# Order of work at the start, in the routing tables and at the end of a transformer layer with routed experts

### Which function is being tuned?

```
x = x + attention(layernorm(x))        # x: 8 x 512 x 256
  k, q, v = einsum(W_K, x), einsum(W_Q, x), einsum(W_V, x)     # 16 heads of 64
  out = W_O @ (softmax(causal(k q) / 8) v)
x = x + experts(layernorm(x))
  gates = softmax(xt @ gate_w); topk_g, topk_i = top_k(gates, 2)
  tok_w = topk_g.sum(-1); sel[n, e] = e in topk_i[n]
  h = gelu(xt @ w1[e] + b1[e]); y = h @ w2[e] + b2[e]
  out[n] = tok_w[n] * sum over e of sel[n, e] * y[e, n]
```

### Which lines change?

At the start the first Q goes into a PSUM bank of its own, the first weights are split ahead of the first transposes' low parts, the copy of K between partition halves is issued before the last weights' load, and the V products of the first sequence stand behind the first head's scores. The places of routed tokens come from three products instead of eight, with running sums over tiles made by four small VectorE steps ahead of them. ScalarE and VectorE take finished units earlier within a head. The block tables, made in one piece at head 8 of the last sequence, are cut into six parts at heads 5 to 10; the arithmetic is the same. After the attention the last head's transposes and outputs stand ahead of the first block's product. In the last stage sums of gathered rows are placed later, and those of the sixth sequence come after the dense sequences' results, tile by tile, with its store in two halves.

```
     HEAD, GATES, COMPARE, SELECT, SLOTS, WEIGHTS = range(6)
-    STEPS = {True: (2, 3, 1, 4, 6, 2), False: (2, 3, 1, 4, 0, 2)}
+    STEPS = {True: (2, 3, 1, 8, 6, 2), False: (2, 3, 1, 4, 0, 2)}
...
+        def tiles_chosen(r):
+            return rank_space(r)[:, 512:512 + NT * NE].rearrange("p (t e) -> p t e", t=NT)
+
         kq_bank = bank("kq_bank")
         aux_bank = bank("aux_bank")
         sc_bank = [bank(f"sc_bank{i}") for i in range(3)]
         pt_bank = [bank(f"pt_bank{i}") for i in range(2)]
         z_bank = bank("z_bank")
         start_bank = end_bank = [aux_bank, z_bank]
+
+        q_bank = [pt_bank[0] if pair == 0 else kq_bank for pair in range(NPAIR * NB)]
         up_bank = [kq_bank, pt_bank[0]]
...
         d_got = [sem(f"d_got{i}") for i in range(2)]
+        d_last = [sem(f"d_last{t}") for t in range(NT)]
         got_sum, got_used = sem("got_sum"), sem("got_used")
...
-        COMBINE_AT = {(0, 3): 0, (0, 6): 1, (1, 0): 2, (1, 3): 3, (1, 6): 4, (1, 7): 5}
+        COMBINE_AT = {(0, 4): 0, (0, 7): 1, (1, 2): 2, (1, 5): 3, (1, 7): 4}
+
+        TABLES_IN = (5, 6, 7, 8, 9, 10)
...
                          x[1].rearrange("(t p) d -> p t d", p=P)).then_inc(d_x1, 16)
+            def duplicate(pair):
+
+                sp.wait_ge(kq_lo, 2 * pair + 1)
+                need(sp, d_dup, 32 * pair)
+                for head, (src, dst) in enumerate(((0, 64), (64, 0))):
+                    sp.dma_start(k_dup[dst:dst + 64, pair % 2, head, :, :].bitcast(F32),
+                                 k_dup[src:src + 64, pair % 2, head, :, :].bitcast(F32)).then_inc(d_dup, 16)
+
+            duplicate(0)
             sp.wait_ge(w_lo, 2)
...
             sp.dma_start(gate_raw[:, :, :], gate_w.rearrange("(c p) e -> p c e", p=P)).then_inc(d_small, 16)
-
-            def duplicate(pair):
-
-                sp.wait_ge(kq_lo, 2 * pair + 1)
-                need(sp, d_dup, 32 * pair)
-                for head, (src, dst) in enumerate(((0, 64), (64, 0))):
-                    sp.dma_start(k_dup[dst:dst + 64, pair % 2, head, :, :].bitcast(F32),
-                                 k_dup[src:src + 64, pair % 2, head, :, :].bitcast(F32)).then_inc(d_dup, 16)
-
-            duplicate(0)
             duplicate(1)
...
-            for b in range(NS):
+            for b in range(NS - 1):
                 if b == 3:
...
             store_result(NS + 1)
-            sp.wait_ge(d_out, 16 * NB)
+            for u in range(2):
+                sp.wait_ge(got_used, NS + u)
+                sp.dma_start(out[NS - 1][u * 2 * P:(u + 1) * 2 * P, :].rearrange("(t p) d -> p t d", p=P),
+                             x_tiles(NS - 1, 2 * u, 2).rearrange("p (t d) -> p t d", t=2)).then_inc(d_out, 16)
+            sp.wait_ge(d_out, 16 * (NB + 1))
...
                                                 bass.IndirectOffsetOnAxis(ap=index[:, r, t, k:k + 1], axis=0))\
-                            .then_inc(d_got[r % 2], 16)
+                            .then_inc(d_last[t] if r == NS - 1 else d_got[r % 2], 16)
...
                     r = slice(64 * head, 64 * head + 64)
-                    last = act.activation(q_stk[r, pair % 2, head, :], kq_bank[r, :], ACT.Copy)
+                    last = act.activation(q_stk[r, pair % 2, head, :], q_bank[pair][r, :], ACT.Copy)
                 last.then_inc(kq_hi, 1)
...
                     weight_hi(b2_raw, b2s[0], d_b2, 16 * NT, moe_w_hi)
-                if b == NB - 1 and h == 15:
                     weight_hi(w1_raw, w_part(1, 0).rearrange("p (a n) -> p a n", a=NT), d_w2, 16 * NT, moe_w_hi)
...
             q_hi(0)
-            for t in range(2):
-                take_unit(("v0", 0, t), start_bank[t])
             for b in range(NB):
                 for h in range(NH):
                     head, p = b * NH + h, h // 2
                     pair = b * NPAIR + p
+                    last_unit = units_before(b, h)[-1:]
+
+                    behind_q = [unit for unit in last_unit if unit[0] == "mxt" and unit[2] == 0]
+                    if not behind_q:
+                        for unit in last_unit:
+                            take_unit(unit)
                     if h % 2 == 0 and pair >= 2:
                         z_part(pair - 2)
                     if pair + 1 < NPAIR * NB:
                         (k_hi if h % 2 == 0 else q_hi)(pair + 1)
-                    for unit in units_before(b, h)[-1:]:
+                    for unit in behind_q:
                         take_unit(unit)
...
                     if head == 0:
-                        for t in (2, 3):
+                        for t in range(NT):
                             take_unit(("v0", 0, t), start_bank[t % 2])
...
             z_part(last_pair - 1)
+            pt_copy(last_head, 0)
+            pt_copy(last_head, 1)
             xg_hi(0)
+            pt_copy(last_head, 2)
+            gate_exp(NS)
             xg_hi(1)
-            gate_exp(NS)
-            for unit in range(3):
-                pt_copy(last_head, unit)
+            z_part(last_pair)
             hidden(0)
-            z_part(last_pair)
...
                     o = slice(64 - 64 * head, 128 - 64 * head)
-                    last = dve.tensor_tensor(q_stk[o, pair % 2, head, :], kq_bank[r, :],
+                    last = dve.tensor_tensor(q_stk[o, pair % 2, head, :], q_bank[pair][r, :],
                                              q_stk[r, pair % 2, head, :].bitcast(F32), ALU.subtract)
...
                     link(dve.tensor_scalar(sel[:, :, :], rank, 1.5, None, ALU.is_lt))
+
+                    upto, chosen = tiles_chosen(r), sel[:, :, :].bitcast(F32)
+                    link(dve.tensor_copy(upto[:, 0, :], chosen[:, 0, :]))
+                    for t in range(1, NT):
+                        link(dve.tensor_tensor(upto[:, t, :], upto[:, t - 1, :].bitcast(F32), chosen[:, t, :], ALU.add))
                 else:
...
-            def block_tables():
+            def block_tables(part):
...
-                dve.wait_ge(d_scatter, 16 * 2 * NT * NS)
-                dve.wait_ge(aux_ready, aux_at["v1", NB - 1, 3] + 1)
...
+                if part == 0:
+                    dve.wait_ge(d_scatter, 16 * 2 * NT * NS)
...
+                if part == 1:
...
+                if part == 2:
...
+                if part == 3:
+                    dve.wait_ge(aux_ready, aux_at["v1", NB - 1, 3] + 1)
...
+                if part == 4:
...
+                if part == 5:
...
                             take_places(unit[1])
+                        if unit in split_at and not (unit[0] == "mxt" and unit[2] == 0):
+                            xnt_lo(unit)
                     if h % 2 == 0 and pair >= 2:
                         z_part(pair - 2)
                     mask_and_max(head)
                     for unit in units_before(b, h):
-                        if unit in split_at:
+                        if unit[0] == "mxt" and unit[2] == 0:
                             xnt_lo(unit)
...
                         weight_lo(gate_raw[:, :, :], gates_w[:, :, 0, :], gates_w[:, :, 1, :], gates_hi, 1, gates_lo)
-                    if b == NB - 1 and h == 8:
-                        block_tables()
+                    if b == NB - 1 and h in TABLES_IN:
+                        block_tables(TABLES_IN.index(h))
...
             last_pair = NPAIR * NB - 1
+            z_part(last_pair - 1)
             route_head(NS)
-            z_part(last_pair - 1)
             xg_lo(0)
             xg_lo(1)
+            z_part(last_pair)
             hidden_lo(0)
-            z_part(last_pair)
             for j in range(NBLK):
...
                 last.then_inc(got_used, 1)
+
+            def combine_last(r):
+                parts = got[r % 2]
+                for t in range(NT):
+                    first, second = (parts[:, (k * NT + t) * D:(k * NT + t + 1) * D] for k in range(2))
+                    dve.wait_ge(d_last[t], 16 * 2)
+                    dve.tensor_tensor(first, first, second, ALU.add).then_inc(got_sum, 1)
+                    dve.wait_ge(got_sum, r + 1 + t)
+                    last = dve.scalar_tensor_tensor(x_tiles(r, t, 1), first, tok_w[:, r, t:t + 1], x_tiles(r, t, 1),
+                                                    ALU.mult, ALU.add)
+                    if t % 2 == 1:
+                        last.then_inc(got_used, 1)
...
             result(ND - 1, range(NT))
+            combine_last(NS - 1)
...
                 q, cols = pair // NPAIR % 2, pair % NPAIR
-                need(pe, kq_lo, 2 * pair + unit)
-                split_product(kq_bank[:, :],
+                bank = q_bank[pair] if unit == 1 else kq_bank
+                if pair == 1 and unit == 0:
+                    pe.wait_ge(kq_lo, 1)
+                elif pair > 0:
+                    pe.wait_ge(kq_lo, 2 * pair + unit)
+                split_product(bank[:, :],
                               [([w[r][:, c, cols * P:(cols + 1) * P] for r in range(2)],
...
                 pe.wait_ge(route_step, routed(r, SELECT))
```

(76 more changed lines are left out.)

35 lines of the change are left out of this document (11 added, 24 removed).

### What did one profiled run look like?

How to read it: one execution, slowest core, us unless ns; L and a number is a source line. 1 busy time by engine, 2 the same in 40 slices (tenths; PEclk the granted TensorE clock), 3 DMA queues, 4 the chain that set the end, 5 groups by cost and what they waited for, 6 DMA issues and landing times.

```text
span 1108.1 us, 19688 instructions
## 1 busy us (share of the span) xinstructions
PE 1023.0 (92%) x6424; PEld 814.5 (74%) x6424; DVE 723.7 (65%) x2231; ACT 775.5 (70%) x1984; POOL 444.1 (40%) x732
## 2 busy tenths in 40 slices
PE   4999999999999999999999999999999797799785
PEld 3767777777787777777777777777778475788674
DVE  4766566767665667576666666767665765676655
ACT  3887878776877687777877787777776667375322
POOL 3332324324432453235323532263225224365775
PEclk9999999999999999999999999999999898999989
DMA  6511202112111121112111211112102173266354
GB/s 209 153 39 40 51 27 50 32 37 59 54 39 38 54 62 39 39 54 63 39 38 44 72 40 39 39 61 55 36 24 77 39 214 93 89 219 199 104 172 142
DMA packets 41924, 82.35 MB, mean 74 GB/s; under 512 B 5664, under 2 KB 21856, under 8 KB 41824
## 3 DMA queue, kind: packets, MB, share of 16 engines
q1 hardware_dynamic: 37216, 68.51, 21.7%
q0 software_dynamic: 4608, 12.59, 3.6%
HBM read 24.95 MB, written 22.54 MB: 43 GB/s over the span
## 4 chain that ended last, share of the span: by engine, by line
PE 71%; DVE 9%; ACT 8%; POOL 4%; issue 4%; DMA 3%; SPq 0%; POOLq 0%; DVEq 0%
PE kq_bank L1199 17%; PE aux_bank L1199 17%; PE z_bank L1280 12%; PE sc_bank L1248 11%; PE pt_bank L1262 10%; POOL v_sb L535 4%; DVE s_sb L828 3%; ACT pt_sb L601 2%; ACT s_sb L589 2%; DMA xnT<-grouped_x 2%; PE aux_bank L1291 1%; DVE q_stk L817 1%; ACT k_dup L575 1%; PE aux_bank L1224 1%; ACT v_sb L565 1%
## 5 line engine op out<-in xcount | busy, mean ns | idle before, releaser
L451 POOL TENSOR_SCALAR s_sb<-s_sb,row_inv 128x512 f32<-128x512 f32 x488 | 253.1, 534 | 527.5 <-DVE row_inv L837 524.8
L589 ACT ACTIVATE s_sb<-s_sb,neg_max 128x512 f32<-128x512 f32 (+3 forms) x512 | 282.6, 557 | 13.0 <-DVE neg_max L828 10.4
L828 DVE CUSTOM_DVE_ANT_0 s_sb<-sc_bank,mask 128x512 f32<-128x512 f32 (+3 forms) x512 | 220.7, 487 | 99.8 <-PE sc_bank L1248 99.6
L1199 PE MATMUL kq_bank<-xnT,w_split 128*128 128x512 f32 x792 | 218.4, 412 | 8.4 <-DVE w_split L750 3.7
L601 ACT ACTIVATE pt_sb<-pt_bank 128x512 f32<-128x512 f32 (+1 forms) x384 | 199.0, 518 | 28.8 <-PE pt_bank L1262 28.2
L1262 PE MATMUL pt_bank<-ident,s_sb 128*128 128x128 f32 x1280 | 188.7, 279 | 23.3 <-ACT pt_sb L601 22.2
L1248 PEld LDWEIGHTS sc_bank<-k_dup,q_stk 128*128 128x128 f32 x1024 | 173.0, 190 | 21.3 <-DVE q_stk L817 0.3
L1199 PEld LDWEIGHTS kq_bank<-xnT,w_split 128*128 128x128 f32 x792 | 142.3, 193 | 58.8 <-issue 27.2
L1248 PE MATMUL sc_bank<-k_dup,q_stk 128*128 128x512 f32 (+3 forms) x1024 | 178.4, 317 | 0.0
L1262 PEld LDWEIGHTS pt_bank<-ident,s_sb 128*128 128x128 f32 x1280 | 141.2, 141 | 44.7 <-issue 35.4
L1280 PE MATMUL z_bank<-pt_sb,v_sb 128*64 128x512 f32 (+3 forms) x1024 | 165.9, 445 | 0.0
(11 more groups left out here) (188 smaller groups left out, 1100.5 us busy)
## 6 DMA issues: line engine op xcount, KB each, us to landing
k_dup<-k_dup SPq DMA_DIRECT2D x128, 256.0 KB
xnT<-grouped_x SPq DMA_DIRECT2D x31, 256.0 KB, 2.7
grouped_y<-pt_sb SPq DMA_DIRECT2D x31, 256.0 KB, 2.2
x_sb<-x SPq DMA_DIRECT2D x8, 512.0 KB, 7.2
y<-x_sb SPq DMA_DIRECT2D x8, 512.0 KB, 3.5
v_sb<-w SPq DMA_DIRECT2D x8, 256.0 KB, 4.6
grouped_x<-mask SPq DMA_DIRECT2D x8, 256.0 KB, 2.8
grouped_x<-mask SPq DMA_DIRECT2D x1, 1792.0 KB, 8.3
```

What stands on the lines that cost most here:

```text
L451: last = pool.tensor_scalar(s, s, row_inv[:, head % 2, t:t + 1], 1.0, ALU.mult, ALU.mult)
L589: act.activation(s, s, ACT.Exp, bias=neg_max[:, head % 2, t:t + 1], scale=-1.0, accum_out=row_sum[:, head % 2, t:t + 1]).then_inc(exp_done, 1)
L828: dve.tensor_tensor_reduce(out=s_sb[:, head % 2, S_AT[t]:S_AT[t] + n], in0=sc_bank[unit][:, at:at + n], in1=mask[:, SEQ - n:SEQ], scale=-S ...
L1199: last = pe.matmul(out_ap, s, v, start=(n == 0), stop=(n == len(terms) - 1))
```

### What were the times without the change?

| | before |
|---|---|
| median of 3 runs | 1106.83 us |
| profiled execution | 1110.13 us |
| its span | 1108.1 us |
| TensorE matmul busy | 1023.0 us (92%) |
| VectorE busy | 723.7 us (65%) |
| ScalarE busy | 775.5 us (70%) |
| GpSimd busy | 444.1 us (40%) |
| mean granted TensorE clock | 0.984 of full |
| chain of waits: TensorE, VectorE, ScalarE, GpSimd | 71%, 9%, 8%, 4% |

### What was predicted before the run?

TensorE was taken to bound the attention part, the first nine tenths of the span, so work or waits removed there count almost one for one; 4 + 6 + 6 + 2 + 3.5 = 21.5 us gave 1085 us, range 1076 to 1095.

### Faster or slower?

Faster: a run takes 1.2% less time than it did.

The changed kernel took 1094.43 us (median of 4 executions, 1091.4 to 1109.08), the kernel before 1107.42 us beside it; the ratio is 0.9882, 95% interval 0.9857 to 0.9907. One of the four, 1109.08 us, counts as a slow execution (granted clock 0.970 against 0.983 to 0.989); the median of the other three is 1093.48 us. In a second comparison, with 12 executions, it took 1099.35 us (1093.91 to 1108.83) against 1107.11 us; ratio 0.9932, interval 0.9904 to 0.996. So it is faster, by about 8 to 13 us, and its executions lie further apart than those of before (1103.38 to 1110.72 us in 21).

The account below looks back on a forecast made before the run.

Parts of the forecast that it names:

- Start: First heads: earlier split of the first weights and Q not waiting for K's copy, 5 us less about 1 us waiting: 4 us.
- the V products only move behind the scores and are paid there: Kernel start: V's products cost the same behind the first scores; about 1 us of new waiting was allowed.
- Places of the routed tokens (ranks): Six routed sequences: five fewer products each at about 0.257 us, 7.7 us; with four small VectorE steps, 6 us.
- Tables: Block tables, 870.03 to 885.98 us: TensorE idle 6 to 8 us; spread over six heads, 6 us net gained.
- Last head: Last head of the attention: its transposes fill part of the 3.51 us gap at 931.95 us; 2 us gained.
- Its transposes fill part of the gap: Last head: its transposes go into part of the 3.51 us gap at 931.95 us, counted as 2 us.
- End: After the last gather's landing: only the last tile left for VectorE, and half the store; 3.5 us gained.
- The feared other side: From head five: table parts wait for scattered rows, hold up masks by 3 us or more; about 1112 us, slower chance 0.03.

### Why was the prediction right in its direction and too large in its sum?

The forecast was 1085 us, 21.5 us less than the kernel before, as a sum of five gains; 1094.43 us was measured, 12 to 13 us less, and 1099.35 us in a longer series. The range of 1076 to 1095 us held the first by its edge alone, and with luck: 3.9 us came from a reordering that the sum did not have. The main cause of the gain is the block tables cut into six parts: with them in one piece again the heads 120 to 123 took 29.59 us instead of 21.07 us, 8.5 us. The gain falls short for two causes. In the profiled executions four of the five terms brought less than forecast, most of all the fewer products for the routed tokens' places: 0.5 us instead of 6 us. And in many executions time is lost besides by a wait that the change moved: TensorE now stands idle 0.77 us right ahead of the 16 small products of the gate's logits, and its clock then falls. With that wait covered by other work, and nothing else altered, the kernel took 1086.58 us.

Point by point:

- Start, 4 us forecast: the first K earlier, the first Q in a bank of its own. By the ninth head 2.2 us were won in the profiled executions, about 3 us where the clock does not fall at the first scores. The mechanisms were right: K starts 2.49 us earlier, and with Q back in K's bank the ninth head starts 3.9 us later. What failed is "the V products only move behind the scores and are paid there", with 1 us for new waiting. TensorE now waits 2.97 us for the copy of K, in the place that V used to fill. With the first two V products back in front, and ScalarE's copies of them ahead of the exponentials, the ninth head started at 71.91 us instead of 75.63 us: the move costs 3.7 us, about 0.9 us of it by the low clock at the first scores. With the products in front and the copies left behind the exponentials it started at 76.94 us; there TensorE waits 3.13 us for ScalarE.

- Places of the routed tokens (ranks), 6 us forecast for three products in place of eight. This is the term that was mis-sized most. It took a row's 0.257 us for the time that a product costs, but neighbours start 0.11 to 0.12 us apart: eight products took 0.91 us and three take 0.33 us, and the wait ahead of them grew from 0.47 to 0.97 us, for the running sums on VectorE. With eight products put back the heads 16 to 64 took 337.19 us instead of 337.01 us, 0.09 us for each ranked sequence, about 0.5 us in all.

- The order in which finished units are taken was in the diff and had no term in the sum. With the old order back the heads 16 to 112 took 679.45 us instead of 675.54 us, so it is worth 3.9 us where the clock stays up. It is also what moved the wait. Before, and with the old order put back, TensorE waited 0.89 us ahead of V's six dense products at head 14; now VectorE and ScalarE free that bank earlier, V runs at once, and the wait comes up behind it, ahead of the logits.

- The clock, not forecast. In an execution of 1110.07 us (the change with the first V products in front) the granted clock was 0.77 over the two heads behind a sequence's logits, where it was 1.00 in one of 1093.48 us; Q took 2.91 us instead of 1.61 us, and the two heads 3.2 us longer. The unaltered change spread over 1093.91 to 1108.83 us in 12 executions, with a mean granted clock of 0.970 to 0.976 in the longest four. With the logits behind the dense Q product six executions lay between 1084.22 and 1088.15 us. With the logits in place and only the copy that they wait for made earlier, six lay between 1086.82 and 1091.63 us. So the falls come with the idle time ahead of the small products and go with it. Why one execution falls and another with the same order does not, no run here shows. The Trainium skill, "TensorE: Matmul & The Clock Gate", section "A second HAM failure mode: psum-queue depth-cycling", tells of short idle stretches between groups of products that make the clock go to and fro. That agrees with these runs in kind; but the page's products have 512 columns, and here 0.89 us of idle time ahead of such products came without a fall.

- Tables, 6 us forecast for the product stream no longer standing still, 8.5 to 8.8 us measured. The mechanism was right. The idle time was sized from the page's slice (6 to 8 us) and then cut for the work that stays on VectorE; that work cost almost nothing in the new heads, and the low clock behind the wait went with it.

- Last head, 2 us forecast for its transposes in a gap of 3.51 us; 1.1 us were lost between the two profiled executions, which is within what that stretch differs by. No gain is there, and the last head's outputs end 16.6 to 17.7 us after its scores' start, 15.8 us before. "Its transposes fill part of the gap" left out that the diff also moves ScalarE's copy of the second expert weights from head 15 to head 14. There ScalarE waits 2.14 us for the load of the biases and copies for 1.90 us ahead of the last head's exponentials, so the transposes that were put first have to wait 3.84 us. With both copies at head 15 the last head's outputs ended after 12.7 us, and the stretch from the last head to the first gather was 108.08 us, against 110.96 us with the change and 109.83 us before.

- End, 3.5 us forecast for one tile instead of four behind the last landing, and half the store; 1.6 us measured. That path became shorter, and by no less than forecast: from the last landing to the drain of SyncE, which waits for the stores, it is 3.4 us instead of 7.7 us. What failed is that it was taken for the only path. GpSimd's own drain at the program's end is over 7.9 us after its last gather instruction. Before, that was 1.6 us ahead of SyncE's (1106.2 against 1107.8 us); now it is 1.5 us behind (1091.2 against 1089.7 us) and sets the end. The last landing takes 4.06 us instead of 2.76 us, beside three stores close together, but that costs nothing: with the last 512 KB store issued behind the others it took 2.92 us, and the end came no earlier.

The feared other side did not come: the tables' parts held up no masks by 3 us.

### What carries over to other kernels?

A row's duration of a small product is no price: take the distance between starts, and ask whether another engine's result is what the group waits for anyway. When an order on a helper engine changes, follow the wait to where it comes up next; idle time ahead of dense products did no harm here, the same idle time ahead of many small products cost up to 3.2 us in a sequence, and moving one group of products behind a dense one won it back. Before a tail is shortened, look at when each engine is done, not only at the chain that ended last: here GpSimd was 1.6 us behind it, and the rest of the shortening won nothing. And read a diff for small moves that ride along, such as a copy put one head earlier: it can hold up an in-order engine in front of work that the same diff means to speed up.

### What did the runs show of the hardware?

The granted clock can make the same program take 1093.91 us in one execution and 1108.83 us in another, and the place is readable: in the traces of the change and of its variants with the logits in place the lost time stands at the same heads (14 and 15 of a sequence, 1.2 to 1.8 us each), with different sequences hit in different executions. Both ways of removing 0.77 us of idle time narrowed the spread to 4 to 5 us. Three stores issued close together lengthened a gather's last landing to 3.81 to 4.24 us in twelve kernels, from 2.92 us in the one that issued the large store last. And GpSimd's drain at the end of the program was over 7.9 us after its last gather instruction in all fourteen traces, although that gather's data had landed 2.8 to 4.2 us after the instruction's start.
